# A cross-attention block with a mixture of experts on one core: three barriered programs become one, and the experts' first product swaps its operands

### What does this kernel compute?

```python
x = x + xattn(layernorm(x), ctx, mask)        # 16 heads of 64, projections wq wk wv wo with biases
x = x + moe(layernorm(x))

def moe(x):                                   # x: 2048 x 256, 8 experts, F = 1024
    probs = softmax(x @ Wg)
    vals, idx = top_k(probs, 2)
    weights = vals / (sum(vals) + 1e-9)
    y_e = silu(x @ W1[e] + b1[e]) @ W2[e] + b2[e]
    shared = silu(x @ Ws1 + bs1) @ Ws2 + bs2
    return sum_e cw[e] * y_e + 0.1 * shared
```

### What was edited?

All three blocks become one block without a barrier between them; each engine's list runs from attention straight into the shared layer and the experts, and all loops are written out.

- **Weights.** Each raw weight has a place of its own, and its low part is written over it. wq and wk are loaded and split in halves; ACT writes high parts after the first transposes, DVE or POOL the low ones. Biases are loaded as 96 contiguous rows and turned by one PE transpose that PE waits for first (`brow_in`).
- **Second norm's turning and the logits inside attention.** For chunks 0 to 2 the 8 transposes (`z_turn`) and the 24 logit matmuls (`logits`) stand in PE's list in pairs 3 to 7 of the following chunk; ACT and DVE split the result there (`z_hi`, `z_lo`). Chunk 3's follow the shared layer's up(3) and up(5). Ws1 and Ws2 are loaded and split at the end of attention.
- **Shared layer.** PE's list is up for eight column groups, then down, per chunk, with down written column group by column group so that it can start before the last silu. `prefix` (the router's two matmuls) stands after up(9). POOL makes the low parts for the first 12 groups, DVE for the rest.
- **Experts.** W1 is the stationary operand: 16 matmuls of 128 columns per block, so the hidden rows come out already turned. The 8 transposes of hb and the copies are gone, and the bias becomes ACT's per-partition bias in 8 silus of 128x128. W1 is loaded anew for every block, by ACT's queue, three blocks ahead into four buffers. `xs` has six buffers, and DVE's `yw` waits for the scatter two blocks back instead of the last one.

The core of the diff:

```diff
-                def up(i, u):
-                        for k in range(KC):
-                            last = nc.tensor.matmul(bank_h[h][:, :], xsT[:, u % 2, k, :],
-                                                    we1[:, bass.ds(slot, 1), k, h * 512:(h + 1) * 512]...
+                def expert_up(i):
+                    pe.wait_ge(w1_in[i % U], 16 * (i // U + 1))
+                    pe.wait_ge(s["xsT_c"], i + 1)
+                    for h in range(2):
+                        if i:
+                            pe.wait_ge(s["hsilu"], 2 * i)
...
+                        for c in range(NF // 2):
+                            f = h * NF // 2 + c
+                            for k in range(KC):
+                                last = nc.tensor.matmul(bank_h[h][:, c * P:(c + 1) * P], w1_home[i % U][:, k, f * P:(f + 1) * P],
+                                                        xsT[:, i % 2, k, :], start=k == 0, stop=k == KC - 1)
+                        last.then_inc(s["g1"], 1)
...
+                for i in range(NBLK):
+                    if i + 1 < NBLK:
+                        expert_up(i + 1)
+                    if i + 2 < NBLK:
+                        rows_t(i + 2)
+                    expert_down(i)
```

```diff
+                def load(i):                                   # ACT
+                    if i >= XU:
+                        act.wait_ge(s["added"], 16 * (i - XU + 1))
+                    act.dma_start(xs[:, i % XU, :], slots[i * P:(i + 1) * P, :]).then_inc(xs_in[i % XU], 16)
+                    e = act.value_load(ebi[0:1, 0, i:i + 1], min_val=0, max_val=NE - 1)
+                    act.dma_start(w1_home[i % U], w1[bass.ds(e, 1), :, :]...).then_inc(w1_in[i % U], 16)
...
+                for i in range(NBLK):
+                    if i + 1 < NBLK:
+                        silu(i + 1)
+                    if i + 2 < NBLK:
+                        rows_t(i + 2)
+                    if i + 3 < NBLK:
+                        load(i + 3)
```

```diff
+                for n in range(G * NF):                        # PE, shared layer
+                    up(n)
+                    if n == 3:
+                        for k in range(KC):
+                            z_turn(G - 1, k, (bank_q, bank_k)[k])
+                    if n == 5:
+                        pe.wait_ge(s["x2"], 2 * G)
+                        logits(G - 1)
+                    if n == NF + 1:
+                        prefix()
+                    if n % NF == NF - 1:
+                        down(n // NF)
```

More of the change, by code:

```diff
@@ L42, in xattn_moe_kernel @@
     F = w1.shape[2]
+    NF = F // P
+    TE = TILES * NE
     NBLK = 2 * TILES + NE - 1
@@ L128, in xattn_moe_kernel @@
         ctx_v = ctx_in.rearrange("b k c -> k b c")
[L130 to L139 removed]
+        out_f = out.rearrange("b s c -> (b s) c")
+        out_v = out.rearrange("b (t p) c -> p (b t) c", p=P)
+        rows_v = lambda w: w.rearrange("(k p) n -> p k n", p=P)
@@ L310, in _ @@
+                pool.wait_ge(s["added"], 16 * NBLK)
             @block.vector
@@ new lines, in up @@
+                def up(n):
+                    g, f = n // NF, n % NF
+                    if n >= 2:
+                        pe.wait_ge(s["silu"], n - 1)
+                    else:
+                        pe.wait_ge(s["ex"], 2 * N)
+                        pe.wait_ge(s["ws1_lo"], 4)
+                    for k in range(KC):
+                        last = three(bank_s[n % 2][:, :], lambda lo: cols(wv_lo if lo else wv_hi, F)[:, k, f * P:(f + 1) * P],
+                                     lambda lo: zT(lo, g)[:, k, :], k == 0, k == KC - 1)
+                    last.then_inc(s["hp"], 1)
@@ L937, in xattn_moe_kernel @@
-        e_.close()
-        s.update({n: sem(n) for n in "we_ready xsT_p xsT_c g1 hbias hsilu hT_p hTc_act hTc_dve g2 yadd yw_s added nopped".split()})
-        xs_in = [sem(f"xs_in{i}") for i in range(U)]
-        bank_h, bank_x, bank_y, bank_hT = bank_s, bank_q, bank_m, bank_t
-        LOOP = (NBLK - 3) // U
-        def steps(eng, step):
-            with eng.Fori(0, LOOP) as j:
-                for u in range(U):
-                    step(U * j + u, u, U, j)
-            for i in range(U * LOOP, NBLK):
-                step(i, i % U, NBLK - 1 - i, i // U)
```

1083 lines of the change are left out of this document (553 added, 530 removed).

### What did one profiled run look like?

One profiled execution on the slowest core, in us unless ns is written; L12 is line 12 of the kernel. 1 busy time (PEld: TensorE's weight loads), 2 busy tenths in 40 slices (PEclk: granted clock), 3 DMA queues, 4 the chain that ended last, 5 costly groups with the idle time before them and its releaser, 6 DMA issues. The chain is left out here.

```text
span 788.2 us, 12864 instructions
## 1 busy us (share of the span) xinstructions
PE 710.8 (90%) x4032; PEld 542.7 (69%) x4033; DVE 336.8 (43%) x686; ACT 285.9 (36%) x834; POOL 213.3 (27%) x231
## 2 busy tenths in 40 slices
PE   2789999999999975998889679999999999999995
PEld 2566786686788755978779637676766666667673
DVE  4357548728845642267232113333333332333331
ACT  3277536626744630351453112222222222222220
POOL 2064215214322321436740001212122121221212
PEclk9999999999999987579999979999999999999998
DMA  7300100370000003812320001525254334521210
GB/s 206 97 4 1 43 1 1 111 203 1 1 1 2 1 1 94 285 56 73 107 96 27 27 22 35 157 40 154 41 157 117 81 88 111 156 34 34 29 28 2
DMA packets 44786, 53.65 MB, mean 68 GB/s; under 512 B 9964, under 2 KB 39468, under 8 KB 44620
## 3 DMA queue, kind: packets, MB, share of 16 engines
q1 hardware_dynamic: 27324, 39.03, 15.2%
q0 software_dynamic: 7232, 8.68, 6.4%
q10 hardware_dynamic: 10192, 5.45, 2.9%
HBM read 37.22 MB, written 16.84 MB: 69 GB/s over the span
## 5 line engine op out<-in xcount | busy, mean ns | idle before, releaser
L1068 PE MATMUL bank_s<-we,xsT 128*128 x312 | 143.4, 603 | 2.5 <-issue 1.3
L1091 PE MATMUL bank_m<-we,hbT 128*128 x624 | 141.8, 380 | 3.2 <-issue 2.0
L1091 PEld LDWEIGHTS bank_m<-we,hbT 128*128 128x128 f32 x624 | 115.6, 190 | 19.4 <-issue 5.3
L202 POOL TENSOR_TENSOR stage<-stage,rsum 128x480 f32<-128x480 f32 x64 | 63.6, 995 | 188.9 <-DVE rsum L375 188.9
L271 ACT ACTIVATE stage<-bank_s,nmax 128x120 f32<-128x120 f32 x256 | 88.2, 370 | 47.3 <-DVE nmax L371 47.3
L1068 PEld LDWEIGHTS bank_s<-we,xsT 128*128 128x128 f32 x312 | 57.3, 194 | 60.7 <-issue 60.7
L994 ACT ACTIVATE hb<-hb 128x512 f32<-128x512 f32 x78 | 49.2, 630 | 130.2 <-DVE hb L1025 130.2
L1025 DVE TENSOR_TENSOR hb<-bank_s,stage 128x512 f32<-128x512 f32 x78 | 53.9, 691 | 82.8 <-PE bank_s L1068 82.5
L976 POOL TENSOR_TENSOR nop<-nop 128x1 f32<-128x1 f32 x39 | 7.3, 188 | 243.3 <-DVE yw L1041 243.3
L1036 DVE TENSOR_TENSOR yb<-bank_m,stage 128x256 f32<-128x256 f32 x39 | 16.6, 425 | 122.2 <-PE bank_m L1091 122.2
L977 POOL DMA_INDIRECT out_dram<-yw,xs x39 | 60.8, 1559 | 17.4 <-issue 16.5
(11 more groups left out here) (208 smaller groups left out, 1357.5 us busy)
## 6 DMA issues: line engine op xcount, KB each, us to landing
we<-in_L_ffn_W SPq DMA_DIRECT2D x16, 1024.0 KB, 7.5
slots<-stage SPq DMA_DIRECT2D x1, 5167.5 KB, 23.0
xs<-slots ACTq DMA_DIRECT2D x39, 132.5 KB, 2.1
stage<-in_L_ffn_b SPq DMA_DIRECT2D x8, 512.0 KB, 8.7
xg<-in_x SPq DMA_DIRECT2D x4, 512.0 KB, 4.2
stage<-in_L_ffn_Ws SPq DMA_DIRECT2D x2, 1024.0 KB, 6.9
out_dram<-xall SPq DMA_DIRECT2D x4, 512.0 KB, 3.0
stage<-in_L_xattn_Wv SPq DMA_DIRECT2D x1, 1024.0 KB, 9.4
```

The source lines that it names most:

```text
L202: nc.gpsimd.tensor_tensor(pt, pt, rsum[:, n % 2, h, :].rearrange("p (t a) -> p t a", a=1).broadcast_to([P, GT, SK]), ALU.mult).then_inc(s[ ...
L1068: last = nc.tensor.matmul(bank_h[h][:, :], xsT[:, u % 2, k, :], we1[:, bass.ds(slot, 1), k, h * 512:(h + 1) * 512].rearrange("p a n -> p ( ...
L1091: last = nc.tensor.matmul(bank_y[:, 0:C], hbT[:, f, :], we2[:, bass.ds(slot, 1), f, :].rearrange("p a c -> p (a c)"), start=f == 0, stop=f ...
```

### What were the times without the change?

| | |
|---|---|
| median of 3 runs | 789.79 us |
| the profiled execution: its own time | 789.91 us |
| its span, first to last instruction | 788.2 us |
| mean granted TensorE clock | 0.956 of 2.4 GHz |

### Did it help?

Run time went down by 10.6%.

The changed kernel takes 705.63 us (median of 4 runs, 704.35 to 707.41) against 789.06 us (4 runs, 786.34 to 791.42): a ratio of 0.8945, with a 95% interval of 0.891 to 0.8981. I had predicted 704 us and a range of 684 to 748. The profiled execution took 705.76 us, 703.9 of it span.

A forecast was written before the change was run, and what follows sets the result against it. PE was taken to bound attention and experts, while the middle stage held late or slow work. From a 788.2 us span, -2 + 6 - 54.5 - 36 gave 701.7, plus 1.7 around it: 704 us, range 684 to 748.

The forecast's parts named there:

- Start, -2: Up to the first q projection: wq's first half split early, values later behind Wv's split; -2 us, bounds -5 and +4.
- Attention, +6: Attention: transposes and logit matmuls of three chunks add 10.3 us to PE's list, partly in idle time; +6, bounds 0 and +20.
- The high bound (the clock): Attention: the +20 us end of the bounds, for the clock falling to 1.2 GHz in or after the logits.
- Middle, -54.5: Router and shared layer: PE's list of 93.4 us plus 2 for waits, 95.4 against 149.9; gain 54.5, bounds 45 and 57.
- Experts, -36: Experts: steps gain 31.4 us, entry 7.5, less 3 charged for W1 loads; -36, bounds -45 and +5.
- The +3 for W1's congestion: Experts: 3 us charged for six W1 loads that do not fit beside W2 loads.
- Rival 1: Experts' first product: weight loads do not hide behind 128 columns, record 0.214 us, 830 us in all; chance 0.06.
- Rivals 2 and 3: Experts: W1 late every time, 736 to 846 us, chance 0.12; scatter chain becomes the bound, 738 to 757 us, chance 0.10.
- rival 2: Experts: W1 comes late every time, landing beyond 8.3 us lengthens the period; 736 to 846 us; chance 0.12.
- Rival 4: Middle: PE still waits for low parts, router or scatters, or runs at half clock; 20 us stay, 724 us; chance 0.06.

The follow-up runs named there:

- The new start: Changed kernel with its start reordered (both residual sums on VectorE, context turned and split first, Wv split in halves, biases turned after x): 698.09 us, ratio 0.8861.
- logits_moved: Changed kernel with the third chunk's router products moved from attention into the shared layer and the other chunks' spread in pieces: 704.79 us, ratio 0.8935.
- late_scatter: Changed kernel with 15 additions of 128x512 on GpSimd ahead of the first of the 32 scatters into the slots: 713.6 us, ratio 0.9046.
- router_first: Changed kernel with the last chunk's turning, logits and prefix products put ahead of the shared layer's first up product: 721.95 us (one run).
- old_up: Changed kernel with the experts' first product in its old form (rows stationary, 512 columns of W1 moving, eight transposes), W1 still loaded per block: 738.3 us (one run).
- w1_once: Changed kernel with W1 loaded for the first four blocks only, so the output is not the reference's: 706.12 us, ratio 0.8942.
- w1_later: Changed kernel with each block's W1 load issued one block later, its rows still loaded three blocks ahead: 838.97 us (one run).
- logits_spread: Changed kernel with each chunk's 24 router products spread in pieces of six between other steps instead of one run: median 709.27 us, ratio 0.8952.
- filled: The kernel "best" with the shared layer's first two up products issued inside the last two pairs of attention: 696.72 us, ratio 0.8831.
- best: Changed kernel with reordered start, first values copied out before Wk's split, third chunk's router products moved to the shared layer, others spread: 696.87 us, ratio 0.8833.

### Why was the prediction right, and where it was off?

The mechanism was right: the middle's gain is work put beside TensorE's list and under its cover, the experts' gain is the transposes that go. That the sum came within 2 us is in part luck, since errors of both signs cancel: in the experts, 3 us charged for nothing against a tail that grew by 2.6.

- **Start, -2, measured -1.2.** The step is right in kind: the split of Wv, not of Wq, is what TensorE waits for (4.9 us until 20.35), and q follows the values at once (30.28). The new start shows that this whole stretch had 7.5 us in it, which I had not looked for: the sums on GpSimd ahead of the variance, and a whole matrix split where half would do. Which of these made it, no run shows apart.
- **Attention, +6, measured +6.6.** TensorE's busy time rose by 11.1 (266.05 - 254.94), near the 10.3 of the list, and its idle time fell from 17.0 to 12.5, the part that lay in idle time. The high bound (the clock) showed behind the products, not in them (0.68 over 139.7 to 145.0). How much of it was paid no run shows by itself; that the steps wait for VectorE anyway, and so hide a part, is what the longer waits of "logits_moved" suggest.
- **Middle, -54.5, measured -51.7.** 98.2 us instead of 95.4. Two terms were too small: down's records are 0.120 us apart (399.80 to 400.16 is three) where I had 0.117 from the earlier trace rows, 384 x 0.003 = 1.1; and the lowered clock behind the last chunk's logits (322 to 326) costs (1 - 0.58) x 4.0 = 1.7, which had no place in my sum. The waits were 2, as charged. Times within it came some 3 us late (places at T + 39.6 instead of T + 36) and didn't matter, because of the 13 us of cover; "late_scatter" measured that cover, and "router_first" that without it the router costs 16 us. How the other 35 us divide between splitting in place, the fewer barriers and the order by chunks was read from the traces and not tried part by part: before, TensorE waited 5.2 us at the barrier and 14.2 for low parts, under 2 in all now, and the 96 logit products that took 20.6 us at clock 0.50 are 24 in 2.6 at full clock.
- **Experts, -36, measured -38.0.** Record 0.1116 instead of 0.113, period 7.245 instead of 7.30. From the second product to the last down: 38 x (8.126 - 7.268) = -32.6, where I had -31.4 (7.268 is (689.51 - 413.33) / 38). Of it 29.7 is the form by "old_up". The rest is the 0.14 us of which I said that loop branches and a few waits for the scatter made them: outside the six steps beside the expert loads and the two ends, no step of its trace is longer than 7.99, so no branch shows. Entry: 14.3 to 6.3, -8.0, where I had -7.5; 2.4 of it is the waiting for the rows, 2.8 the first product (6.59 us before, at a clock of 0.56 over 457.5 to 464.1, 3.82 now), 2.0 the bias and turning between the first two products. The +3 for W1's congestion was 0. Not foreseen was the tail: from the last scatter's issue to the end of the span 6.5 us before (781.69 to 788.2), 9.1 after. It is 9.1 in "w1_once" and 9.2 in "old_up" too, so neither W1's stream nor the product's form makes it; its cause stays open.
- **Rival 1** (loads not hidden, 830 us) is gone by the record of 0.1116: with it goes, for this case, the rule of the Trainium skill ("TensorE: Matmul & The Clock Gate", Part 3, "The mechanism") that a load overlaps running matmuls only when the row group differs; the same section's first paragraph also lets a load for the background weight buffer be pulled ahead, which the 0.1116 doesn't contradict. All rows are used here, and the loads listed at 192 ns stand beside products.
- **Rivals 2 and 3** (W1 late, the scatters' chain): landings of 5.6 and at most 7.6 us stay under the lead of 9.35, and no output scatter held a block. "w1_later" shows that rival 2 was a real cliff, one block away. The taking of turns that the Trainium skill describes ("DMA: Bandwidth & Descriptors", "Queues, rings and completion order") could not be seen in the time: what it did to a W1 load beside a W2 load stayed within the lead.
- **Rival 4** (the middle not doing what it says): 2.8 of its 20 us.

The errors of the terms (+0.8, +0.6, +2.8, -2.0) add up to 2.2 us in the span.

### What carries over to other kernels?

Where a stage is long because TensorE waits or runs slow, and not because it has much to do, add up its own list, give every chain beside it the time at which it must be done, and look at the margin: here 13 us of margin made a router chain, 32 scatters and 37 MB of loads free, and one block less of lead made the loads cost 133 us. Before taking work off an engine, see whether it stands in time in which that engine would wait anyway; 2.7 us of products taken from attention brought 2.8 us more of waiting, and the attention ended only 1.2 us earlier. Look at the first 30 us too: an order that serves the first product was worth 7.5 us, and spreading the router products a microsecond at most.

### What did the runs show that I had not expected?

- TensorE's clock falls behind narrow products although TensorE is never idle in them. Nine of the profiled kernels keep the first two chunks' 24 products of 8 columns in one run each: in all nine the clock fell to 1.2 GHz behind one of the two, in none behind both. In the four that spread these products it fell behind neither. Seven have the last chunk's in one run inside the shared layer, and in all seven the clock fell behind it (0.58 over 322 to 326 in the changed kernel); of the five that spread it, in four the clock stayed up there.
- These products are not the only cause. In the last pairs of attention the clock fell without them too (290.5 in "logits_moved", 286, ahead of them, in "logits_spread"), and in "filled" at 275 and at 305.5. In "best" it fell nowhere between 30 and 345 us. Each of these is one profiled execution, and what decides between the places stays open.
- At the start the rows show value products 0.43 us apart until 28.4 us in the changed kernel and 0.23 behind it, while the granted clock is listed as 1.00 throughout (14 to 31 us). The shared layer's products, also of 512 columns, are 0.43 apart at a listed 0.50 (322.55 to 324.68) and 0.23 at 1.00. So I read the early ones as run at the lower level, and there trust the spacing rather than the column.
- A wait has a second price: after the rows came 4.7 us late the first product took 5.76 us instead of 3.82, and with W1 late ten products took 5.4 to 6.8 instead of 3.85.
